# A graph-attention layer: the single-row loads of a gathered tile spread over two issuing engines, one tile in 48 in place of one in 96

### What is the reference?

```python
# 6250 nodes, 206250 edges sorted by dst, 8 heads of 12; K, Q, V = x @ W + b; E = edge_attr @ We + be
score = K[src] * Q[dst] / sqrt(12) * E
score = exp(clip(score.sum(-1), -5, 5))
wV = segment_sum(V[src] * score, dst, 6250)
Z = segment_sum(score, dst, 6250)
out = layernorm(x + wV / (Z + 1e-6))
```

### Which lines change?

The loop over 24 groups becomes a loop over 12 in iterations 2 to 32, and in each of its 31 iterations the last tile of the last group is fetched by single-row loads (before: 15 tiles). SyncE loads 54 of the rows and ScalarE 74, into a landing buffer `far`, one iteration ahead; ScalarE copies `far` into the slot's buffer. Row numbers are read in batches of 18 to 21, and SyncE reads the 12 window starts of an iteration by one load. Pieces are of 192 nodes; the rest is one tile of 106 nodes; VectorE's three steps for a next pass over the windows stand ahead of the last sums; the rest's store is split over two queues.

```diff
-ACT_ROWS = [6 if 2 <= k < BODY - 1 else 2 if k == 1 else 0 for k in range(BODY)]
+FARS = LOOP_END - LOOP_START + 1
+SP_ROWS = [6] * 9
+SP_CHUNKS = [range(0, 3), range(3, 6), range(6, 9)]
+SP_FIRST = 3
+ACT_ROWS = [6, 7, 7, 7, 6, 6, 2, 6, 7, 7, 7, 6]
+ACT_CHUNKS = [range(0, 3), range(3, 6), range(6, 9), range(9, 12)]
-PIECE_PARTITIONS = 95
+PIECE_PARTITIONS = 96
-REST_PARTITIONS = (NODES - PIECES * PIECE) // PIECE_TILES
+REST_PARTITIONS = NODES - PIECES * PIECE
...
-        kv_far = sb("kv_far", [P, GROUP_TILES, 2 * DIM])
+        far = sb("far", [P, 2 * DIM])
...
+        def load_row(eng, row, value, landed):
+            eng.dma_start(far[row:row + 1, :].rearrange("p (a b) -> p a b", a=2),
+                          kv_table[bass.ds(value, 1), :].rearrange("p (a b) -> p a b", a=2)).then_inc(landed, 16)
...
+                def far_rows(i, u):                                   # SyncE, at the end of each step
+                    k = (u - SP_FIRST) % KV_SLOTS
+                    of = i + 1 if u >= SP_FIRST else i
+                    if k >= len(SP_ROWS) or isinstance(of, int) and not LOOP_START <= of <= LOOP_END:
+                        return
+                    for chunk in SP_CHUNKS:
+                        if chunk[0] == k:
+                            indices[:] = load_indices(sp, P * (of - LOOP_START) + sum(SP_ROWS[:k]),
+                                                      sum(SP_ROWS[j] for j in chunk))
+                    if k == 0:
+                        sp.wait_ge(far_copied, fars_done(p, of))
+                    for row in range(sum(SP_ROWS[:k]), sum(SP_ROWS[:k + 1])):
+                        load_row(sp, row, indices.pop(0), far_rows_sp)
...
-                    start = sp.value_load(start_i[0:1, bass.ds(g, 1)], min_val=0, max_val=LAST_WINDOW)
+                    if isinstance(i, int):
+                        start = sp.value_load(start_i[0:1, bass.ds(g, 1)], min_val=0, max_val=LAST_WINDOW)
+                    else:
+                        if u == 0:
+                            _, values = nc.values_load_multi_w_load_instructions(
+                                start_i[0:1, bass.ds(g, KV_SLOTS)], engines=[sp.engine], ...)
+                            starts.update(enumerate(values))
+                        start = starts.pop(u)
...
+                with pool.Fori(LOOP_START, LOOP_END) as i:            # GpSimd
+                    for s in range(KV_SLOTS):
+                        gather_group(i, s)     # FAR_TILE (3) tiles for the last slot, else 4
...
+                def copy_far(i):                                      # ScalarE, at the end of step u == 0
+                    act.wait_ge(far_rows_sp, 16 * sum(SP_ROWS) * fars_done(p, i))
+                    act.wait_ge(far_rows_act, 16 * sum(ACT_ROWS) * fars_done(p, i))
+                    act.wait_ge(msg_ready, done(p, i, 0, -1))
+                    nc.scalar.copy(kv[FAR_SLOT][:, FAR_TILE, :], far[:, :]).then_inc(far_copied, 1)
...
+                    if u == 0 and has_far(i):
+                        copy_far(i)
+                    far_rows(i, u)      # ScalarE's rows for iteration i + 1, as SyncE's, by ACT_ROWS and ACT_CHUNKS
```

More of the change, by code:

```diff
@@ L25 @@
 LOOP_END = GROUPS // KV_SLOTS - 1
-BODY = 2 * KV_SLOTS
-BODIES = LOOP_END // 2
 KV_SLOT_GROUPS = [len(range(s, GROUPS, KV_SLOTS)) - (s < X_GROUPS) for s in range(KV_SLOTS)]
-KV_SLOT_GROUPS[KV_SLOTS - 1] = len(range(KV_SLOTS - 1, GROUPS, BODY))
+POOL_FIRST = X_GROUPS + KV_SLOTS
+FAR_SLOT = KV_SLOTS - 1
 FAR_TILE = GROUP_TILES - 1
-ACT_ROWS = [6 if 2 <= k < BODY - 1 else 2 if k == 1 else 0 for k in range(BODY)]
-FAR_GATHERED = 64 + 16 * FAR_TILE * (BODIES - 1)
+FARS = LOOP_END - LOOP_START + 1
[4 more added lines that the diff above has]
+ACT_CHUNKS = [range(0, 3), range(3, 6), range(6, 9), range(9, 12)]
+FAR_GATHERED = 64 * 2 + 16 * FAR_TILE * FARS
 NODE_TILES = 50
@@ L47 @@
 PIECES = NODES // PIECE
-REST_PARTITIONS = (NODES - PIECES * PIECE) // PIECE_TILES
-REST_HEAD = 80
+REST_PARTITIONS = NODES - PIECES * PIECE
+REST_HEAD = 96
 PIECE_U = 3
@@ L54 @@
 SCALE = HEAD_DIM ** -0.5
-assert LOOP_START == 2 and LOOP_END % 2 == 0 and sum(ACT_ROWS) == P
+assert sum(SP_ROWS) + sum(ACT_ROWS) == P
 assert TILES % GROUP_TILES == 0 and NODES % NODE_TILES == 0 and LAST_WINDOW + WINDOW <= NODES_PAD
-assert PIECES * PIECE + REST_PARTITIONS * PIECE_TILES == NODES and PIECES == GROUPS // KV_SLOTS - 1
+assert PIECES * PIECE + REST_PARTITIONS == NODES and PIECES == GROUPS // KV_SLOTS - 1
 def gnn_resnorm(nc, x_tiles, x_nodes, edge_tiles, src, far_src, dst, first_dst, weights, out):
@@ L131, in gnn_resnorm @@
         kv = [sb(f"kv{s}", [P, GROUP_TILES, 2 * DIM]) for s in range(KV_SLOTS)]
-        kv_far = sb("kv_far", [P, GROUP_TILES, 2 * DIM])
-        far_src_sb = sb("far_src_sb", [1, (BODIES - 1) * P], int32)
+        far = sb("far", [P, 2 * DIM])
+        far_src_sb = sb("far_src_sb", [1, FARS * P], int32)
         edge = [sb(f"edge{s}", [DIM + 1, GROUP]) for s in range(SLOTS)]
@@ L145, in gnn_resnorm, with node_buffers @@
         q_rest = acc_all[:, 0:NODE_TILES * DIM].rearrange("p (t d) -> p t d", d=DIM)
[L148 to L161, removed]
+        def node_buffers(tag, n, tiles):
+            return {"x_res": sb(f"x_res{tag}", [n, tiles * DIM]),
+                    "z": sb(f"z{tag}", [n, tiles, HEADS]),
+                    "rz": sb(f"rz{tag}", [n, tiles, HEADS]),
+                    "attn": sb(f"attn{tag}", [n, tiles * DIM]),
+                    "y": sb(f"y{tag}", [n, tiles * DIM]),
+                    "stats": sb(f"stats{tag}", [n, tiles, 6]),
+                    "mean_var": sb(f"mean_var{tag}", [n, tiles, 2]),
+                    "std": sb(f"std{tag}", [n, tiles]),
+                    "rstd": sb(f"rstd{tag}", [n, tiles]),
+                    "normed": sb(f"normed{tag}", [n, tiles * DIM])}
+        piece_buffers = node_buffers("", PIECE_PARTITIONS, PIECE_TILES)
+        rest_buffers = node_buffers("_rest", REST_PARTITIONS, 1)
         piece_acc = sb("piece_acc", [MSG, PIECE_TILES, PIECE_PARTITIONS])
@@ L177, in gnn_resnorm @@
         x_kv_ps = banks[:, 6:8, 0:4 * DIM].rearrange("p a (b d) -> p a b d", d=2 * DIM)
+        rest_ps = banks[0:REST_PARTITIONS, 7, 0:MSG].rearrange("p (t m) -> p t m", m=MSG)
         node_ps = banks[0:PIECE_PARTITIONS, 7, 0:PIECE_TILES * MSG].rearrange("p (t m) -> p t m", m=MSG)
@@ L215, in gnn_resnorm @@
         kv_ready = [sem(f"kv_ready{s}") for s in range(KV_SLOTS)]
-        far_gathered = sem("far_gathered")
         far_src_ready = sem("far_src_ready")
+        far_rows_sp = sem("far_rows_sp")
         far_rows_act = sem("far_rows_act")
+        far_copied = sem("far_copied")
         edge_ready = [sem(f"edge_ready{s}") for s in range(SLOTS)]
@@ L273, in slot_uses @@
             return p * SLOT_GROUPS[slot(u, k)] + i * (KV_SLOTS // SLOTS) + ((u + k) // SLOTS + 1)
[L275 to L294, removed]
-            else:
[L296 to L312, removed]
+        def kv_uses(i, u):
+            return i + (1 if u >= X_GROUPS else 0)
+        def wait_gathered(eng, i, u):
+            if u == FAR_SLOT and has_far(i):
+                eng.wait_ge(kv_ready[u], 16 * FAR_TILE * i + (64 * LOOP_START - 16 * FAR_TILE * (LOOP_START - 1)))
+            else:
+                eng.wait_ge(kv_ready[u], 64 * kv_uses(i, u))
@@ L313, in load_rows, with has_far, fars_done, load_indices @@
+        def has_far(i):
+            return not isinstance(i, int) or LOOP_START <= i <= LOOP_END
+        def fars_done(p, i, k=0):
+            return p * FARS + i + (k - LOOP_START + 1)
+        def load_indices(eng, first, count):
             _, values = nc.values_load_multi_w_load_instructions(
-                far_src_sb[0:1, bass.ds(P * body + (first - P), rows[k])], engines=[eng.engine],
+                far_src_sb[0:1, first:first + count] if isinstance(first, int)
+                else far_src_sb[0:1, bass.ds(first, count)], engines=[eng.engine],
@@ L315, in load_rows @@
                 min_val=0, max_val=NODES - 1,
                 skip_runtime_bounds_check_because="an index of a node, as those that GpSimd gathers by")
[L317 to L322, removed]
-        def all_groups(eng, step, first, last):
[L326 to L334, removed]
+            return list(values)
@@ new lines, in load_row, with kv_of @@
+        def load_row(eng, row, value, landed):
+            eng.dma_start(far[row:row + 1, :].rearrange("p (a b) -> p a b", a=2),
+                          kv_table[bass.ds(value, 1), :].rearrange("p (a b) -> p a b", a=2)).then_inc(landed, 16)
+        def kv_of(i, u, k=0):
+            return x_kv[u + k] if isinstance(i, int) and 0 <= KV_SLOTS * i + u + k < X_GROUPS else kv[(u + k) % KV_SLOTS]
+        def all_groups(eng, step, first, last):
+            for g in range(first, KV_SLOTS * LOOP_START):
+                step(g // KV_SLOTS, g % KV_SLOTS)
+            with eng.Fori(LOOP_START, LOOP_END) as i:
+                for u in range(KV_SLOTS):
```

(161 more changed lines are left out.)

### What did one profiled run look like?

One profiled execution on the slowest core, in us unless ns is written; L12 is line 12 of the kernel. 1 busy time (PEld: TensorE's weight loads), 2 busy tenths in 40 slices (PEclk: granted clock), 3 DMA queues, 4 the chain that ended last, 5 costly groups with the idle time before them and its releaser, 6 DMA issues.

```text
span 2049.4 us, 47971 instructions
## 1 busy us (share of the span) xinstructions
PE 1776.2 (87%) x8326; PEld 1564.1 (76%) x8326; DVE 1193.6 (58%) x3301; ACT 428.9 (21%) x1773; POOL 1534.1 (75%) x1606
## 2 busy tenths in 40 slices
PE   7599989898988989798898989888798988979896
PEld 5489878787877778687787878777687877778785
DVE  5666656565655556465565556555555655555565
ACT  3311222222222122122212222221222221122222
POOL 6677777777777777777777777777777777777775
PEclk8855555555555555555555555555555555555555
DMA  6655545455554545454454445444454544545442
GB/s 212 186 158 144 147 136 145 135 146 138 141 138 132 140 136 142 130 140 135 134 140 132 140 135 141 135 134 137 133 143 133 140 136 134 138 134 142 136 138 80
DMA packets 214112, 286.62 MB, mean 140 GB/s; under 512 B 60764, under 2 KB 145783, under 8 KB 213800
## 3 DMA queue, kind: packets, MB, share of 16 engines
q0 software_dynamic: 76144, 155.52, 27.9%
q1 hardware_dynamic: 133816, 126.95, 21.6%
q10 hardware_dynamic: 3840, 1.48, 0.3%
HBM read 272.71 MB, written 11.00 MB: 138 GB/s over the span
## 4 chain that ended last, share of the span: by engine, by line
POOL 41%; issue 21%; ACTq 12%; PE 9%; DMA 6%; DVE 5%; ACT 3%; DVEq 1%; SPq 1%; POOLq 1%
POOL kv L494 39%; ACTq L885 8%; DMA kv<-kv_table,idx 5%; ACTq L313 4%; PE banks L971 3%; PE banks L1001 2%; PE banks L989 2%; DVE score L745 1%; POOL kv_far L494 1%; PE banks L909 1%; DVE prod L715 1%; DVEq L736 1%; ACT L851 1%; DVE msg L696 1%; DMA kv_far<-kv_table 1%
## 5 line engine op out<-in xcount | busy, mean ns | idle before, releaser
L494 POOL DMA_INDIRECT kv<-kv_table,idx x1516 | 1454.8, 960 | 474.1 <-issue 445.7
L971 PE MATMUL banks<-w_all,edge 97*128 97x96 f32 x3224 | 797.2, 428 | 133.6 <-DVE prod L730 125.1
L971 PEld LDWEIGHTS banks<-w_all,edge 97*128 97x128 f32 x3224 | 722.9, 329 | 150.2 <-issue 73.9
L1001 PEld LDWEIGHTS banks<-hot,msg 128*104 128x104 f32 x3224 | 645.1, 291 | 137.3 <-issue 127.6
L1001 PE MATMUL banks<-hot,msg 128*104 128x32 f32 x3224 | 595.3, 349 | 38.5 <-issue 28.4
L989 PE MATMUL banks<-q_diag,hot_t 128*128 128x384 bf16 x1209 | 465.6, 523 | 3.3 <-DMA q_diag<-q_table 1.6
L866 ACT CAST hot_t<-banks 128x128 bf16<-128x128 f32 x403 | 107.3, 266 | 1348.5 <-issue 890.3
L715 DVE TENSOR_TENSOR prod<-kv,banks 128x384 f32<-128x384 f32 x379 | 207.0, 546 | 283.0 <-DMA kv<-kv_table,idx 280.7
L696 DVE TENSOR_TENSOR msg<-kv,msg 128x384 f32<-128x384 f32 x379 | 210.9, 556 | 130.7 <-ACT msg L877 127.2
L730 DVE TENSOR_TENSOR prod<-prod,banks 128x384 f32<-128x384 f32 x403 | 221.6, 550 | 10.6
L989 PEld LDWEIGHTS banks<-q_diag,hot_t 128*128 128x128 bf16 x1209 | 158.9, 147 | 81.4 <-issue 73.3
(11 more groups left out here) (92 smaller groups left out, 441.6 us busy)
## 6 DMA issues: line engine op xcount, KB each, us to landing
edge<-in_edge_tiles SPq DMA_DIRECT2D x403, 192.0 KB
kv_far<-kv_table ACTq DMA_DIRECT2D x1920, 0.8 KB
q_diag<-q_table SPq DMA_DIRECT2D x1612, 18.0 KB
kv<-kv_table,idx POOLq DMA_INDIRECT x1516
kv_table<-kv_stage SPq DMA_DIRECT2D x10, 480.0 KB, 3.8
q_table<-q_parts SPq DMA_DIRECT2D x10, 360.0 KB, 2.6
x_buf<-in_x_tiles SPq DMA_DIRECT2D x10, 240.0 KB, 3.7
x_res<-in_x_nodes SPq DMA_DIRECT2D x32, 71.2 KB
```

The source lines that it names most:

```text
L494: nc.gpsimd.indirect_dma_start(out=buffer[:, j, :], out_offset=None, in_=kv_table, in_offset=bass.IndirectOffsetOnAxis(ap=idx[g % KV_SLOTS ...
L971: last = nc.tensor.matmul(e_ps[b1][:, j * DIM:(j + 1) * DIM], edge[s1][:, j * TILE:(j + 1) * TILE], w_edge, start=True, stop=True)
L1001: last = nc.tensor.matmul(sum_ps[b1], msg[b1][:, j, :], hot[slot(u, -1)][:, j, :], start=(j == 0), stop=(j == GROUP_TILES - 1))
```

### What were the times without the change?

| | |
|---|---|
| median of 3 runs | 2048.05 us (2047.6 to 2049.48) |
| profiled execution: its own time / its span | 2051.29 / 2049.4 us |
| TensorE matmul busy | 1776.2 us (87%) |
| GpSimd busy | 1534.1 us (75%) |
| VectorE busy | 1193.6 us (58%) |
| ScalarE busy | 428.9 us (21%) |
| granted TensorE clock, mean | 0.519 |

### Did it help?

Change in run time: +15.0%.

The changed kernel takes 2353.25 us (median of 4, 2346.08 to 2354.49) against 2047.83 us before, measured in the same session: a ratio of 1.1497, 95% interval 1.1478 to 1.1516. It is 305 us slower, where 21 us less were forecast. The profiled execution has a span of 2351.4 us.

The account below looks back on a forecast made before the run. The prediction took GpSimd's gathers, 1.25 us each one after the other, to bound the kernel: 2048 - 20 (16 gathers fewer) - 1.3 (the end) = 2027 us, range 2022 to 2052 us.

Parts of the forecast that it names:

- GpSimd bounds the kernel: Where the change acts, GpSimd's gathers run one after the other, 1.25 us each (0.96 plus 0.29 issue), hardly waiting for anybody.
- 16 gathers fewer are worth 20 us: On GpSimd, gathers go from 31 to 15 fewer by 16, at 1.25 us each: 20 us saved.
- a us or so at the end: At the kernel's end, VectorE's next-pass steps leave the chain (0.7 us or more) and one rest tile replaces two: 1.3 us.
- SyncE needs 53 us in a round: SyncE's DMAs 24 us, 54 rows 23, four batched loads some 5, with a piece's two transfers: 53 us against 59.
- Rows were sized well: Each single-row load was put at 0.43 us of the issuing engine, from ScalarE's 2.60/6; SyncE's 54 add 23 us.
- A group's five DMAs: SyncE's DMAs for each group were put at 0.32 + 1.71 = 2.0 us, 24 us in a round.
- The four batched loads: SyncE's four batched loads in a round were put at some 5 us, a batch of row numbers at most 1.6.
- the margin of 6: SyncE's room in a round of 12 groups: 53 us needed against 59, called little to spare.
- The strongest way to end slower: SyncE's rows come after each group's loads; a round of 60.5 us gives 2078 us; chance of ending slower 0.17.
- ScalarE fits with 52 us: ScalarE's 74 rows and 4 batches of row numbers take 38 us, its own work about 14: 52 us against 59.
- VectorE should not wait for the rows: The landing buffer is filled a round ahead, so VectorE should have no wait for the single-row loads.

### Why was the prediction wrong?

The main cause of the 305 us is SyncE's own instruction stream. With 54 single-row loads, their row numbers and a loop of 12 groups it takes 69.2 us for a round (12 groups), where the gathers on GpSimd take 59. SyncE also issues every group's edge block and Q windows, so its lateness reaches TensorE as a wait for edge blocks (452 us in the run, 4 before), and GpSimd as a wait for VectorE to free buffers (252 us, 22 before). With the 54 loads and their row numbers replaced by one DMA of as many bytes the kernel took 2027.25 us; with 36 of the 54 rows and all the row numbers it took 2108.12.

- *GpSimd bounds the kernel, and 16 gathers fewer are worth 20 us, with a us or so at the end.* This held as a term: 2027.25 us was measured, in one run, where the new load on SyncE was taken away, against a sum of 2027. That they agree so closely is partly chance: beside the kernel before of its own session it is 23.7 us less, where 21 were forecast.
- *SyncE needs 53 us in a round, so it fits into 59.* This is the step that failed. It needs 69.2. Rows were sized well (0.41 us each against 0.43). Three terms were not. A group's five DMAs take 2.5 us in the mean with the register steps between them, not 2.0 (6 us a round too little). The four batched loads take 9.5 us, not 5: a batch of 18 row numbers took 1.41, 3.84 or 1.56 us by its place in the round, the 12 starts 2.64. Their price was read beside a load of 6 numbers, and even by that price, 1.6 us at most, four would be 6.4. And the step back to the head of the loop, 3.7 us with a pause of 3.0 in the instruction stream, was left out, though the trace before has one of 2.6 in every second round. Some 2.5 us more are the register and semaphore steps ahead of each edge block and around the loads.
- A measured number that would have caught it was in the trace before: from 600 to 1790 us SyncE waited 272.7 us for TensorE and 56.8 us for VectorE in 20 rounds, so it had 16.5 us to spare in a round. 54 rows at 0.43 us alone are 23 us, and what leaves with the single start loads is 5 us net: 18 us more for 16.5 us of slack, before any load of row numbers. Measured slack against added work needs no list of all that an engine does; the prediction instead built SyncE's load from its visible DMAs, and the 16 us that it missed were more than the margin of 6 that it saw.
- *The strongest way to end slower is that SyncE falls behind.* The mechanism was named, but at 60.5 us a round (2078 us; its own 2048 + 31 makes 2079) where it was 69.2, and with a chance of 0.17.
- *ScalarE fits with 52 us.* It was not the bound: with its 74 rows kept and SyncE's taken away the time was 2027.25 us, and with its own rows taken away the kernel stayed at 2329.16 us. But its loads were sized too low as well: its batches (20, 19, 15 and 20 row numbers, not 18 to 21) took 13.6 us in a round, not 6.4, and a row 0.38 us, not 0.43, which makes about 56 us.
- *VectorE should not wait for the rows.* It did not wait for them directly, but ScalarE's copy waited 171 us for them. With SyncE's rows detached from that copy the kernel still took 2341.29 us, so this wait was a symptom worth about 12 us.

The Trainium skill's page "DMA: Bandwidth & Descriptors", section "Issuing engines are not separate DMA queues", says that starting DMAs from several engines saves only the sequencer's time to start them, which it calls usually small beside the DMA. Here the sequencer's time, SyncE's 0.41 us for each of the 54 rows, was the limit: with 36 in place of 54 single-row loads on SyncE, 2108.12 us in place of 2353.25.

### What carries over to other kernels?

An engine that only issues DMAs has no busy time in the profile, and can still be full: read its slack from the waits of its queue, as us free in each round of the loop, and compare added issues with that number. Many small DMAs cost the issuing engine about 0.4 us each: a row of 0.8 KB took 0.41 us from start to start, a Q window of 18 KB 0.46. They belong on an engine whose lateness nobody waits for, not ahead of the loads that feed the pipeline (no run here moved all 54 to another engine). When an engine becomes late, large new waits in the profile stand elsewhere (here TensorE waiting for an edge block that was issued late); follow the chain to the issue before blaming the transfer.

### What did the runs show of the hardware that was not expected?

- A register load of many values in one instruction is not cheap: on SyncE one value took 0.27 us, 12 took 2.64 us, and 18 took 1.41, 3.84 or 1.56 us, steadily by the batch's place in the round. It was the same with ScalarE's rows left out (1402/1562/3863 ns, shortest, median, longest), so ScalarE's loads aren't the reason. What goes with the place is the byte where a batch begins in a round's 128 row numbers of 4 bytes. In the changed kernel the batches that begin at a multiple of 16 bytes took 1.41, 1.56 and 1.45 us (18, 18 and 20 numbers, at bytes 0, 144 and 432), the others 3.84, 4.47, 4.25 and 3.41 us (18, 20, 19 and 15 numbers, at 72, 216, 296 and 372). In the kernel before ScalarE's batches of 6 took 0.93 us where they begin at a multiple of 16 and 1.52 us elsewhere. No run moved a boundary, so this is a correlation. The Trainium skill's page "DMA: Bandwidth & Descriptors", section "Latency and other measured facts", gives a floor of about 600 ns for a `tensor_load`. One value here took less than half of that, so the measurement decides.
- Issuing from SyncE and ScalarE at once hardly slows a row's issue on either: in the median it took 228 ns on SyncE with ScalarE's 74 rows in each round and 228 ns without them, and on ScalarE 224 ns both with SyncE's 54 single rows and with one DMA in their place.
- The step back to a loop's head cost SyncE a pause of 3.0 us in each round (median of 30), but 0.2 us in the same loop with one DMA in place of the 54 rows, and 2.6 us with 36 rows. SyncE ran 348, 181 and 294 instructions in a round of these three kernels, so the pause came with the longer loops; why was not tried. Taking single-row loads away thus gives back more than their issues.
